# Recurrent layer: inputs read by token, products in column tiles, and the output stage's elementwise work moved into the steps

**Profile.** The page is one execution under the profiler, slowest core; times in us unless marked ns, Lnnn a source line. Parts: engine busy times, 40 slices in busy tenths (PEclk is TensorE's granted clock), DMA queues, the critical chain, the costliest instruction groups (busy, mean ns, idle before and its releaser), DMA issues. The chain is left out here.

```text
span 1198.0 us, 43113 instructions
## 1 busy us (share of the span) xinstructions
PE 1063.2 (89%) x18494; PEld 792.3 (66%) x18494; DVE 628.5 (52%) x2108; ACT 485.0 (40%) x1423; POOL 408.5 (34%) x1192
## 2 busy tenths in 40 slices
PE   2999999888886988999999999999999998878898
PEld 1999867576764655666666666666666666744557
DVE  8444653599996454333333333333333333978651
ACT  0122553577774435333333333333333333535243
POOL 6000021488886221333233333332233332643420
PEclk9999999999999997999999999999999999979999
DMA  5500000000000000000000000000000000041101
GB/s 198 125 1 1 1 1 1 1 2 2 2 2 1 1 1 3 3 4 3 4 3 4 4 4 3 3 4 3 3 4 4 4 3 3 1 60 25 38 14 40
DMA packets 13468, 17.52 MB, mean 15 GB/s; under 512 B 8873, under 2 KB 11676, under 8 KB 12926
## 3 DMA queue, kind: packets, MB, share of 16 engines
q1 hardware_dynamic: 12522, 12.49, 4.4%
q10 hardware_dynamic: 756, 2.28, 0.5%
HBM read 11.42 MB, written 1.57 MB: 11 GB/s over the span
## 5 line engine op out<-in xcount | busy, mean ns | idle before, releaser
L956 POOL COPY arena<-work 96x32 f32<-96x32 f32 x256 | 53.2, 208 | 390.0 <-DVE work L1055 390.0
L1051 DVE TENSOR_TENSOR scratch<-bank,work 96x64 f32<-96x64 f32 x256 | 56.6, 221 | 192.9 <-PE bank L1014 192.9
L1029 ACT ACTIVATE scratch<-bank 128x96 f32<-128x96 f32 x256 | 64.4, 251 | 230.4 <-PE bank L977 230.4
L1048 DVE TENSOR_TENSOR scratch<-scratch,bank 128x96 f32<-128x96 f32 x256 | 65.0, 254 | 142.4 <-ACT scratch L1029 138.5
L977 PE MATMUL bank<-gru_wh,scratch 128*16 128x96 f32 x4096 | 134.8, 249 | 0.6 <-DVE scratch L1051 0.6
L970 PE MATMUL bank<-gru_wx,work 128*16 128x96 f32 x4096 | 134.7, 249 | 0.0
L977 PE MATMUL bank<-gru_wh,work 128*16 128x96 f32 x4096 | 134.4, 249 | 0.0
L1011 PEld LDWEIGHTS bank<-pick,scratch 128*96 128x96 f32 x512 | 72.0, 165 | 78.3 <-DVE scratch L1048 66.0
L1011 PE MATMUL bank<-pick,scratch 128*96 128x64 f32 x512 | 90.3, 258 | 35.7 <-DVE scratch L1048 35.7
L977 PEld LDWEIGHTS bank<-gru_wh,scratch 128*16 128x16 f32 x4096 | 75.9, 95 | 41.2 <-DVE scratch L1051 40.4
L1034 ACT ACTIVATE scratch<-bank 96x64 f32<-96x64 f32 x256 | 56.4, 220 | 104.8 <-PE bank L1011 104.8
(11 more groups left out here) (163 smaller groups left out, 2017.8 us busy)
## 6 DMA issues: line engine op xcount, KB each, us to landing
arena<-in_mix_b SPq DMA_DIRECT2D x8, 216.0 KB, 9.1
arena<-arena SPq DMA_DIRECT2D x36, 48.0 KB
arena<-in_x_nat ACTq DMA_DIRECT2D x4, 384.0 KB, 5.1
x<-in_x_win SPq DMA_DIRECT2D x1, 1536.0 KB
out_x<-x SPq DMA_DIRECT2D x8, 192.0 KB, 1.9
mix_w<-in_mix_w SPq DMA_DIRECT2D x1, 1296.0 KB, 12.4
gru_wih<-in_gru_wih SPq DMA_DIRECT2D x2, 432.0 KB
conv_k<-in_conv_k ACTq DMA_DIRECT2D x1, 672.0 KB, 8.0
```

The source lines that it names most:

```text
L1029: act.activation(reset, R_PS, ACT.Sigmoid).then_inc(factors_ready, 1)
L1048: dve.tensor_tensor(gated, reset, N_PS, ALU.mult).then_inc(gated_ready, 1)
L1051: dve.tensor_tensor(kept[0:C, :, :], ZT, h_t[0:C, odd, :, :], ALU.mult).then_inc(parts_ready, 1)
```

**Old kernel.**

- time, median of 3 runs: 1198.25 us (1198.08 to 1198.37)
- the profiled execution's own time: 1199.8 us
- its span: 1198.0 us
- mean granted TensorE clock: 0.981
- recurrence, first to last step: 466 to 1018 us, 256 steps
- output stage: 1018 to 1061 us
- PE busy: 1063.2 us (89%), 18494 instructions
- VectorE busy: 628.5 us (52%)
- ScalarE busy: 485.0 us (40%)
- GpSimd busy: 408.5 us (34%)

**Task.**

```python
xz = jnp.einsum('bhwc,dc->bhwd', xn, w_in).reshape(B, H * W, -1)
x_inner, z = jnp.split(xz, 2, axis=-1)
fwd = _bigru(x_inner, ...)
bwd = jnp.flip(_bigru(jnp.flip(x_inner, 1), ...), 1)
y = jax.nn.silu(fwd + bwd) * jax.nn.silu(z)
y = jnp.einsum('bld,cd->blc', y, w_out).reshape(B, H, W, C)
return x + y
# one step of one chain:
r = jax.nn.sigmoid(gxt[:, :h] + gh[:, :h])
z = jax.nn.sigmoid(gxt[:, h:2 * h] + gh[:, h:2 * h])
n = jnp.tanh(gxt[:, 2 * h:] + r * gh[:, 2 * h:])
hn = (1.0 - z) * n + z * hprev
```

**Modification.**

`x_norm_t` is laid out as token, then image, so that the inputs of one token are contiguous; TensorE reads them from there, and GpSimd's staging copies go. The products that yield 96 output rows (`inputs_n`, both `pick` products and the new gate product) are issued as three column tiles of 32. The output stage's gate product and its SiLU (as a sigmoid and a product) are done in slots of 8 tokens in 64 steps of the first half. In the second half GpSimd adds each new state into the one stored for the same token from the other direction, and the SiLU of the sum and the product with the gate are done in slots of 8 tokens in every other step, four slots after the last step. The output stage keeps the output product, with its weights read from `y_gate` at a stride of 16 elements, the addition to `x` and the statistics. On VectorE the wait for the stored state and the wait for `zt_done` change places.

```diff
--- before.py
+++ after.py
@@ -132,7 +132,8 @@
         arena = sb("arena", [P, 16384])
         x_nat = arena[:, 6144:9216].rearrange("p (t c) -> p t c", c=C)
         mixed = arena[:, 0:6144].rearrange("p (t c) -> p t c", c=INNER)
-        hist = arena[0:C, :].rearrange("p (d h t b) -> p d h t b", d=2, h=2, b=IMAGES)
+        state_sum, y_gate = (arena[0:C, q * 2 * TOK * IMAGES:(q + 1) * 2 * TOK * IMAGES].rearrange("p (q t b) -> p q t b", q=2, b=IMAGES)
+                           for q in range(2))
         PLANES = 3 * IMAGES
         spec_all = arena[:, 0:FREQS * PLANES]
         spec = spec_all[0:C, :].rearrange("p (f q b) -> p f q b", q=3, b=IMAGES)
@@ -140,7 +141,7 @@
         v_exp = arena[:, 0:4 * 2 * PAIRS * 2 * HD].rearrange("p (j v) -> p j v", j=4)
         mix_out = arena[:, 11536:11536 + FREQS // CORNERS * C]
         x_spat = arena[:, 11536:11536 + TILES * C].rearrange("p (t c) -> p t c", c=C)
-        x_norm_t = sb("x_norm_t", [P, IMAGES, TOK])
+        x_norm_t = sb("x_norm_t", [P, TOK, IMAGES])
 
         ident = sb("ident", [P, P])
         zeros = sb("zeros", [P, BANK])
@@ -886,7 +887,7 @@
                         for h in range(HALVES):
                             half = slice(h * P, (h + 1) * P)
                             op = act.activation(
-                                x_norm_t[0:C, i, half].rearrange("p (r w c) -> p r w c", w=2, c=WS),
+                                x_norm_t[0:C, half, i].rearrange("p (r w c) -> p r w c", w=2, c=WS),
                                 T_BANKS[(turn - 2) % 4][0:C, half].rearrange("p (w r c) -> p r w c", w=2, c=WS), ACT.Identity,
                                 bias=cols[:, GL_B:GL_B + 1], scale=cols[:, GL_G:GL_G + 1])
                         op.then_inc(placed, 1)
@@ -924,52 +925,90 @@
         stride = BANK // cols_n
         natural = "p (c b) -> p c b"
         h_t = work[:, :, 0:cols_n].rearrange("p j (c b) -> p j c b", b=IMAGES)
-        x_step = work[:, :, 64:64 + 2 * IMAGES].rearrange("p j (d b) -> p j d b", d=2)
         kept, less = (scratch[:, 512 + q * cols_n:512 + (q + 1) * cols_n].rearrange(natural, b=IMAGES) for q in range(2))
         cand = scratch[0:C, 512 + 2 * cols_n:512 + 3 * cols_n].rearrange(natural, b=IMAGES)
         reset, update, gated = (scratch[:, q * C:(q + 1) * C] for q in range(3))
         R_PS, Z_PS, N_PS = (bank[q][:, 0:C] for q in range(3))
         ZT = bank[3][0:C, 0:cols_n].rearrange(natural, b=IMAGES)
         PRE = [bank[4 + q][0:C, :].rearrange("p (t c b) -> p t c b", t=stride, b=IMAGES) for q in range(2)]
-        banks_clear, x_ready, x_used, r_done, z_done = (
-            sem("gr_banks_clear"), sem("gr_x"), sem("gr_x_used"), sem("gr_r"), sem("gr_z"))
+        banks_clear, r_done, z_done = sem("gr_banks_clear"), sem("gr_r"), sem("gr_z")
         factors_ready, update_ready, gated_ready, pre_done, cand_ready = (
             sem("gr_factors"), sem("gr_update"), sem("gr_gated"), sem("gr_pre"), sem("gr_cand"))
         zt_done, parts_ready, ht_ready, saved = (
             sem("gr_zt"), sem("gr_parts"), sem("gr_ht"), sem("gr_saved"))
 
+        gate_done, gate_act, gate_ready, state_act, gate_state, y_ready = (
+            sem("gr_gate"), sem("gr_gate_act"), sem("gr_gate_ready"), sem("gr_state_act"), sem("gr_gate_state"), sem("gr_y"))
+        run = 8
+        G_PS = [bank[6 + j][0:C, 0:run * IMAGES].rearrange("p (t b) -> p t b", b=IMAGES) for j in range(2)]
+        act_s = scratch[0:C, 1024:1024 + 2 * run * IMAGES].rearrange("p (j t b) -> p j t b", j=2, b=IMAGES)
+
+        def placed(tokens):
+
+            r, w = divmod(tokens.start // run, 2)
+            first = r // WS * P + w * WIN + r % WS * WS
+            return slice(first, first + run)
+
+        def gate_slot(s):
+
+            if s >= TOK // 2 or s % 8 not in (0, 1, 6, 7):
+                return None
+            n = s // 8 * 4 + (0, 1, 6, 7).index(s % 8)
+            return n, n % 2, slice(n // 2 * run, (n // 2 + 1) * run)
+
+        def state_slot(s):
+
+            if s < TOK // 2 + run or s % 2 == 0:
+                return None
+            m = (s - TOK // 2 - run) // 2
+            k, back = m // 4, m % 4 // 2
+            first = TOK // 2 - run * (k + 1) if back else TOK // 2 + run * k
+            return m, m % 2, slice(first, first + run), TOK // 2 + run * (k + 1)
+
+        last_slots = [state_slot(TOK + 2 * m + 1) for m in range(4)]
         with nc.Block() as block:
             @block.gpsimd
             def _(pool):
-                def stage(s, j):
-
-                    pool.tensor_copy(x_step[0:C + 1, j, 0, :], x_norm_t[0:C + 1, :, bass.ds(s, 1)].rearrange("p b o -> p (b o)"))
-                    pool.tensor_copy(x_step[0:C + 1, j, 1, :], x_norm_t[0:C + 1, :, bass.ds(s * -1 + (TOK - 1), 1)].rearrange("p b o -> p (b o)"))\
-                        .then_inc(x_ready, 1)
-
-                for s in range(2):
-                    stage(s, s)
+                def gate_by_state(slot):
+                    m, q, tokens, steps_needed = slot
+                    pool.wait_ge(saved, steps_needed)
+                    pool.tensor_tensor(y_gate[:, q, placed(tokens), :], y_gate[:, q, placed(tokens), :], state_sum[:, q, tokens, :], ALU.mult)\
+                        .then_inc(gate_state, 1)
 
                 def step(s, turn, ahead):
                     odd = turn % 2
+                    fw, bw = state_sum[:, :, s, :], state_sum[:, :, TOK - 1 - s, :]
                     pool.wait_ge(ht_ready, s + 1)
-                    pool.tensor_copy(hist[:, 0, :, bass.ds(s, 1), :].rearrange("p h o b -> p h (o b)"), h_t[0:C, 1 - odd, 0:2, :])
-                    pool.tensor_copy(hist[:, 1, :, bass.ds(s * -1 + (TOK - 1), 1), :].rearrange("p h o b -> p h (o b)"),
-                                     h_t[0:C, 1 - odd, 2:4, :]).then_inc(saved, 1)
-                    if ahead(2):
-                        pool.wait_ge(x_used, s + 1)
-                        stage(s + 2, odd)
-
+                    if s < TOK // 2:
+                        pool.tensor_copy(fw, h_t[0:C, 1 - odd, 0:2, :])
+                        pool.tensor_copy(bw, h_t[0:C, 1 - odd, 2:4, :]).then_inc(saved, 1)
+                    else:
+                        if s == TOK // 2:
+                            pool.wait_ge(saved, s)
+                            pool.wait_ge(gate_ready, TOK // 4)
+                        pool.tensor_tensor(fw, fw, h_t[0:C, 1 - odd, 0:2, :], ALU.add)
+                        pool.tensor_tensor(bw, bw, h_t[0:C, 1 - odd, 2:4, :], ALU.add).then_inc(saved, 1)
+                    if state_slot(s):
+                        gate_by_state(state_slot(s))
                 recurrence(pool, step, turns=4)
+                for slot in last_slots:
+                    gate_by_state(slot)
 
             @block.tensor
             def _(pe):
-                def inputs(j, gate, out):
+                def gate_part(slot):
+                    n, q, tokens = slot
+                    at_least(pe, gate_ready, n - 1)
+                    for quad in range(C // 32):
+                        rows_q = slice(quad * 32, (quad + 1) * 32)
+                        op = pe.matmul(G_PS[n % 2][rows_q, :, :], gru_z[:, q, rows_q], x_norm_t[:, tokens, :], start=True, stop=True)
+                    op.then_inc(gate_done, 1)
+
+                def inputs(s, gate, out):
 
                     for c in range(CHAINS):
-                        op = pe.matmul(out[32 * c:32 * c + IMAGES, :], x_step[:, j, c // 2, :],
-                                       gru_wx[:, c, gate * C:(gate + 1) * C], start=True, stop=False, skip_group_check=True)
-                    return op
+                        pe.matmul(out[32 * c:32 * c + IMAGES, :], x_norm_t[:, s if c < 2 else TOK - 1 - s, :],
+                                  gru_wx[:, c, gate * C:(gate + 1) * C], start=True, stop=False, skip_group_check=True)
 
                 def hidden(state, gate, out, start, stop):
 
@@ -981,20 +1020,22 @@
                 def inputs_n(c, q, first):
 
                     forward = c < 2
-                    token = first if forward else first * -1 + (TOK - stride)
+                    token = first if forward else TOK - stride - first
                     slots = PRE[q][:, :, c, :] if forward else PRE[q][:, ::-1, c, :]
-                    pe.matmul(slots, gru_wx[:, c, 2 * C:3 * C], x_norm_t[:, :, bass.ds(token, stride)].rearrange("p b t -> p t b"),
-                              start=(c == 0), stop=False, skip_group_check=True)
-
-                def prepare(j):
-
-                    inputs(j, 0, R_PS)
-                    inputs(j, 1, Z_PS).then_inc(x_used, 1)
+                    tokens = x_norm_t[:, token:token + stride, :]
+                    for quad in range(C // 32):
+                        rows_q = slice(quad * 32, (quad + 1) * 32)
+                        pe.matmul(slots[rows_q, :, :], gru_wx[:, c, 2 * C + quad * 32:2 * C + (quad + 1) * 32], tokens,
```

(157 more changed lines are left out.)

**After the run.** Faster: a run takes 5.5% less time than it did.

The changed kernel takes 1132.41 us (1131.39 to 1134.27, 4 runs) against 1198.31 us (1198.08 to 1199.52, 4 runs) for the kernel before: a ratio of 0.945, 95% interval 0.9434 to 0.9466.

A forecast was written before the change was run, and what follows sets the result against it. The recurrence was taken as a four-engine chain in which ZT releases VectorE, the output stage as paced by VectorE, ScalarE and GpSimd; 1198.25 - 9 - 5 + 2 - 27 + 3 + 4 gave about 1166 us, range 1150 to 1184.

The forecast's parts named there:

- the pick products: Recurrence: column tiles load as many weight columns as before, so only a shorter last product gains, 0.02 us in 256 steps, 5 us.
- the exchanged waits: Recurrence: VectorE's wait on the saved state now stands behind that on ZT; a loss, within 2 us charged in all.
- the gain in the output stage: Output stage: falls from 43.1 us to 16 us, 27 us saved, leaving 8 weight loads and VectorE's add and statistics per image.
- The inputs: Recurrence: contiguous reads and overlapping tiles remove the extra 0.08 us of 128 steps, about 9 us with what it hides.
- 4 more as a hedge: Output stage: the part put into the sum of a possible 12 us loss from reading output weights at a stride of 16.
- the ring with GpSimd and ScalarE: Old output stage: VectorE's sums over strided states, ScalarE and GpSimd in a ring set its pace, 43.1 us in all.
- the 2 us of filling: Output stage: start-up time added to 16 images at 0.9 us each, making the forecast 16 us.
- priced the stride at 12 us: Output stage: output weights read at a stride of 16 elements; at half speed the stage takes 12 us more.
- The last slots: End of the recurrence: four leftover slots cost 3 us.
- The collision of GpSimd with VectorE: Recurrence's second half: GpSimd's new work delays VectorE 0.4 us in each of 128 steps, 1217 us; chance of slower 0.04.

**Why the prediction was wrong.**

The forecast was 1166 us, from 1150 to 1184; the kernel takes 1132.41 us. The direction was right. In the recurrence the gain from the pick products was far too small and the exchanged waits had the wrong sign; the gain in the output stage was too large.

**The main cause of the measured 66 us is the shorter step of the recurrence.** It went from 2.159 to 1.954 us and gave 52.4 us over 256 steps (552.7 to 500.3 us). Three parts were measured by undoing each alone in the changed kernel: the column tiles of the two pick products 26 us (1158.5 us without them), the exchanged waits of VectorE 17 us (1149.9 us without), the tiles of the input and gate products 8.5 us (1140.9 us without). That these add to 52.0 of the 52.4 us is in part luck, since a part undone alone also makes the shapes on TensorE alternate. A chain of kernels in which each stands on the one before gives a division that adds by itself: a step is 2.159 us in the kernel before, 2.084 with the waits exchanged alone, 2.049 with the whole change except for the tiles of the pick products, and 1.954 with all of it. Times 256 that is 19 us for the waits, 9 for the inputs and all else, and 24 for the tiles of the pick products.

**The pick products (forecast: 5 us; measured: 26).** The forecast said that tiles load as many weight columns as whole products and so win only a shorter last product, 0.02 us. The step that failed is the count by columns. Six loads of 32 columns take 0.15 us from the first start to the last end, two loads of 96 columns 0.24 us: loads into the three column groups start 0.007 us apart, the whole ones 0.08 us. The Trainium skill, "TensorEngine Tiling (Array Packing)", section "Key Properties", says that different tiles can load weights and multiply in parallel; the trace agrees, with 0.15 against 0.24 us. With both products whole again a step is 0.095 us longer.

**The exchanged waits (forecast: a loss within 2 us; measured: 17 us gained, and 20 us when made alone in the kernel before).** This is the term with the wrong sign. The step that failed is the charge for the order, which took the new order for a small cost. ZT is the second pick product, and VectorE's product with it has to wait for it and for the stored state. With the long-satisfied wait for the stored state named first and the late wait for ZT second, VectorE starts 0.46 us after ZT's first weight load; the other way round, or with the wait for ZT alone, 0.38 us. The trace shows the cause: the wait named second is an instruction of its own ahead of the product, and the product starts 0.066 us after the start of that instruction. Where it is the late wait, this stands in the chain of the step, and 0.066 us in 256 steps are 17 us; where it is the satisfied one, it is over by the time ZT ends. The gap was visible ahead of the change: ScalarE's tanh, with one wait, started 0.03 us after its product's modelled end (703.36 to 703.39 us), VectorE 0.11 us after ZT's (703.52 to 703.63 us).

**The inputs (forecast: 9 us).** The 0.08 us of every step with an input product did vanish, as forecast: steps with an input product and steps with a gate product alike now take 1.95 us on average, within 0.01 us. So the gate products hide in the same gap, and the 9 us of the division above agree with the forecast. Of the two reasons given, the contiguous read and the tiles, the read isn't enough here. With the contiguous read and whole products the product fell from 0.66 to 0.46 us, and the kernel still took 8.5 us more, because the tiled pick product behind it must wait for the whole one to end. What the contiguous layout gives where the pick products are whole too wasn't run alone.

**The change of shape, which the forecast left out.** With one of the two pick products whole and the other tiled the kernel takes 1177 or 1181 us, more than with both whole (1159 us). In each passage between a whole product and tiles the next weight load starts 0.07 us before the last product's modelled end, in the traces shown; between equal shapes it starts while the products run. The Trainium skill, "TensorEngine Tiling (Array Packing)", section "Key Properties", states that a change of the tiling mode drains TensorE; the trace agrees, with these 0.07 us.

**The output stage (forecast: 16 us, and 4 more as a hedge; measured: 29.4 us).** That VectorE's sums and the ring with GpSimd and ScalarE would go, and TensorE's 8 loads an image remain, was right. The step that failed is the duration of a load, taken from the old stage, where 8 contiguous loads took 0.97 us at a granted clock of 1.00, 191 ns each. (The sum then used 0.9 us an image; with 0.97 us and the 2 us of filling it gives 17.5, not 16.) In the new stage a load takes 311 ns and an image 1.74 us, and either of two limits is enough for that. The weights are read at a stride of 16 elements, which takes 310 ns a load at full clock too. And the granted clock is 0.50, 1.2 GHz, where contiguous loads take 333 ns in this stage, and took 1.74 us an image in the last two images of the old one. The Trainium skill, "SBUF — State Buffer", section "Door 1: The DMA port swizzle", says that float32 reads run at full rate only where neighbouring accesses fall in the same 16-byte line; at full clock the trace agrees, 310 ns strided against 191 ns contiguous. With contiguous reads (of the wrong tokens) the kernel took 1131.7 us, at a granted clock of 0.50; with TensorE kept busy through the 4.1 us in which it otherwise waits for the last slots, 1131.6 us. In that run the clock stayed at 1.00 to 971 us and then fell to 0.50 all the same, although TensorE was busy. So the idle time isn't the cause of the low clock over the whole stage; the cause is open, and what contiguous reads at full clock would give in this stage wasn't measured. The forecast had priced the stride at 12 us, near the 13.4 us that the stage took beyond 16, and put only a third of it into the sum; the clock it left out.

**The last slots (forecast: 3 us; measured: 2.4)** were sized about right. **The collision of GpSimd with VectorE,** the strongest way to slower (0.4 us a step), didn't come in the steps, since their work hardly meets: of VectorE's products in the chain only that of the reset gate ran beside GpSimd, in 59 of the 128 steps of the second half, and took 0.25 us with and without it. The product that itself waits for GpSimd is held, off the chain. The steps of the second half are as short as those of the first. Where the two do meet, behind the last step, four of VectorE's products with the gate took 0.45 to 0.50 us instead of 0.29. The forecast had also misread its rows: it took four sums of VectorE for 3.16 us long beside GpSimd's product and 1.23 us long otherwise, but GpSimd's product ran from 1029.11 us, beside three of the four quick sums. VectorE had begun first there, and that product of GpSimd took 2.11 us instead of 1.42; in the slow group GpSimd's product had begun first.

**What to carry to other kernels.**

In a chain that runs through TensorE hundreds of times, keep all products of the chain in one tiling shape: one whole product between tiles costs more than it saves, and undoing tiles one at a time gives a false picture. Where an instruction of VectorE has two waits, name the one that comes late first; it is free to try, and was worth 20 us in the kernel before. Before a stage is priced from rows, ask at which clock and with which stride those rows ran.

**What was not expected of the hardware.**

- Two waits before one VectorE instruction: the one named second is an instruction of its own, and the product starts 0.066 us after it; 0.07 to 0.08 us more when that is the late one, in both kernels. A lone wait costs as little as the good order.
- Tiles and whole products don't overlap: the weight load of the other shape starts 0.07 us before the modelled end of the last product, in every passage looked at.
- A weight load of 128 columns: 191 ns contiguous at 2.4 GHz, 310 ns at a stride of 16 float32 elements at 2.4 GHz, 311 ns strided and 333 ns contiguous at 1.2 GHz. The stride and the low clock don't add.
- The granted clock was 0.50 through the whole output stage of the changed kernel, from 969 to 995 us, although TensorE's rows show it busy. With TensorE kept busy ahead of the stage too, it was 1.00 to 971 us and 0.50 from 972 us on. Why it fell is open.
